# GNN + MoE + attention block on one core: LN(x) in three groups beside the edge-table conversion, and parameter loads placed in the gather

**Profile.** The page is one execution under the profiler, slowest core; times in us unless marked ns, Lnnn a source line. Parts: engine busy times, 40 slices in busy tenths (PEclk is TensorE's granted clock), DMA queues, the critical chain, the costliest instruction groups (busy, mean ns, idle before and its releaser), DMA issues.

```text
span 5129.4 us, 99767 instructions
## 1 busy us (share of the span) xinstructions
PE 3517.0 (69%) x16584; PEld 2463.6 (48%) x16585; DVE 3217.8 (63%) x10640; ACT 1570.7 (31%) x6173; POOL 3343.5 (65%) x3534
## 2 busy tenths in 40 slices
PE   2666666666666666779986666666666666665698
PEld 1444444444444444446664444544444444544357
DVE  5666666666666666773345666666666666666774
ACT  3110000000000000441234555555555555554232
POOL 3777777777777777003326777777777777776550
PEclk9887787888888877969997787777778777777898
DMA  5333333333333333000015555555555555554001
GB/s 163 104 104 105 105 104 104 104 104 103 104 104 104 105 104 103 15 17 1 0 34 156 161 160 159 163 160 158 160 162 157 158 164 159 162 160 130 0 0 50
DMA packets 218827, 560.54 MB, mean 109 GB/s; under 512 B 61555, under 2 KB 90485, under 8 KB 218430
## 3 DMA queue, kind: packets, MB, share of 16 engines
q0 software_dynamic: 151520, 417.33, 28.4%
q10 hardware_dynamic: 29952, 109.07, 6.1%
q1 hardware_dynamic: 36958, 30.73, 1.9%
HBM read 536.64 MB, written 20.26 MB: 109 GB/s over the span
## 4 chain that ended last, share of the span: by engine, by line
POOL 59%; issue 20%; PE 15%; DVE 3%; SPq 1%; DMA 1%; ACT 0%; DVEq 0%; POOLq 0%; ACTq 0%
POOL A L665 30%; POOL G L627 29%; PE PB L1741 3%; PE PB L1754 3%; PE PB L1941 2%; PE PB L1866 2%; PE PB L1873 2%; PE PB L1686 1%; PE PB L1778 1%; PE PB L1877 0%; POOL HST L689 0%; DVE XH L1200 0%; PE PB L1714 0%; DVE PB L872 0%; DVE BS L754 0%
## 5 line engine op out<-in xcount | busy, mean ns | idle before, releaser
L665 POOL DMA_INDIRECT A<-zTab,A x1564 | 1522.6, 974 | 542.9 <-issue 475.9
L627 POOL DMA_INDIRECT G<-hTab,A x1564 | 1493.2, 955 | 519.2 <-issue 476.1
L1644 PE MATMUL PB<-G,S 128*128 x3328 | 1211.3, 501 | 733.5 <-DVE A L829 303.9
L1644 PEld LDWEIGHTS PB<-G,S 128*128 128x128 f32 x3328 | 728.0, 242 | 919.0 <-issue 832.8
L1834 PE MATMUL PB<-G,w 128*128 128x260 f32 x1664 | 647.6, 527 | 476.6 <-DVE A L1153 204.4
L1546 ACT ACTIVATE G<-A,G 128x64 f32 x3328 | 816.9, 333 | 19.9 <-issue 11.2
L839 DVE TENSOR_TENSOR A<-A,PB 128x384 f32 x832 | 458.0, 550 | 572.8 <-PE PB L1646 571.2
L1834 PE MATMUL PB<-G,S 128*128 128x260 f32 x1664 | 597.1, 512 | 196.7 <-DVE G L1178 193.9
L827 DVE TENSOR_SCALAR S<-iota,DLS,WS 128x128 f32<-128x128 f32 x1664 | 594.1, 357 | 182.9 <-issue 85.1
L1834 PEld LDWEIGHTS PB<-G,w 128*128 128x128 f32 x1664 | 387.4, 254 | 613.9 <-DVE A L1153 286.4
L1357 ACT ACTIVATE DLS<-A 128x4 f32 (+1 forms) x416 | 85.4, 205 | 1792.2 <-PE PB L1646 1792.2
(11 more groups left out here) (332 smaller groups left out, 3693.4 us busy)
## 6 DMA issues: line engine op xcount, KB each, us to landing
rows<-dlTab ACTq DMA_DIRECT2D x104, 512.0 KB
HST<-dlTab ACTq DMA_DIRECT2D x104, 512.0 KB
G<-hTab,A POOLq DMA_INDIRECT x1564
A<-zTab,A POOLq DMA_INDIRECT x1564
zTab<-G SPq DMA_DIRECT2D x49, 130.0 KB, 1.9
hTab<-G SPq DMA_DIRECT2D x49, 128.0 KB, 1.7
XH<-in_x_dram SPq DMA_DIRECT2D x3, 2048.0 KB, 15.7
out_dram<-XH SPq DMA_DIRECT2D x48, 128.0 KB
```

What stands on the lines that cost most here:

```text
L627: pool.indirect_dma_start(GU[:, j * UB * SUB + c, :], None, hTab, bass.IndirectOffsetOnAxis(ap=SRCT[:, u * UB * SUB + c:u * UB * SUB + c + ...
L665: pool.indirect_dma_start(R2[:, j * UB * SUB + c, :], None, zTab, bass.IndirectOffsetOnAxis(ap=SRCT[:, u * UB * SUB + c:u * UB * SUB + c + ...
L1644: nc.tensor.matmul(PB[g][:, 0:D], S[:, g, b, :], G[:, ds(row + b * D, D)], start=(b == 0), stop=(b == SUB - 1))
```

**Starting point.**

| | before |
|---|---|
| time, median of 3 runs | 5131.91 us (5130.64 to 5141.9) |
| the profiled execution: time / span | 5131.21 us / 5129.4 us |
| mean granted TensorE clock | 0.818 |
| busy: TensorE / VectorE / ScalarE / GpSimd | 3517.0 / 3217.8 / 1570.7 / 3343.5 us |
| chain that ended last: GpSimd, issue, TensorE, VectorE | 59%, 20%, 15%, 3% |
| of it the first gather's indirect DMAs, the second's | 29%, 30% |

**Task.**

```python
deg = jnp.maximum(segment_sum(ones, dst, 6250), 1.0); n_norm = deg ** -0.5
h   = layernorm(x)                                   # row by row
agg = segment_sum(edge_weight[:, None] * h[src], dst)
y   = agg + eps_weight * h                           # then two linear layers with batchnorm
...
x   = x + L0_gnn                                     # L0_gnn itself ends in "+ h"
# behind it: a mixture-of-experts FFN, a graph attention (second gather), slice attention
```

**Change tried.** LN(x) is no longer written after the seven rounds but in three groups of tiles (0-15, 16-31, 32-48), after rounds 1, 3 and 5 (counted from 0). ScalarE writes it with one activation a tile (scale and bias per row) and SyncE stores two tiles with one DMA, the ring staying at eight tiles, which now lie in `rows4` and `HST`. VectorE writes eps times LN(x) into `YD` straight from x, after the last round. The degree column is cleared by ScalarE in two activations, early. Ten loads of parameters of the middle are issued after the first four units of the gather; the load of eps comes first of all.

```diff
+GROUP1 = (0, 16, 32, T)
+ZERO_HIGH = 19
-        HT = G[:, 2048:4096].rearrange("p (s d) -> p s d", d=D)
+        HT = [rows4[:, i, :] for i in range(4)] + [HST[:, i * D:(i + 1) * D] for i in range(4)]
+        HT2 = [rows4[:, 0:2, :], rows4[:, 2:4, :], *(HST[...] for i in range(2))]     # the same ring in pairs
 # SyncE
+            sp.dma_start(bnp[:, 4, 0:1], epsw...broadcast_to((P, 1))).then_inc(last_in, 16)
             sp.dma_start(lastI[:, :], dst...[:, :, BLK - 1]).then_inc(last_in, 16)
-            sp.dma_start(bnp[:, 4, 0:1], epsw...)
-            sp.dma_start(wr ...), (rt ...), (b1s ...), (b2s ...), (gbB ...) x2, (WZ ...) x2, (aB ...) x2
...
-            for j in range(GC):
+            def store_dl(j):
                 sp.wait_ge(tabf_ready, j + 1)
                 sp.dma_start(dlTab[j * P:(j + 1) * P, :], tf[:, j % 2, 0, :]).then_inc(dl_stored, 16)
                 if j + 2 < GC:
                     load_src(j + 2)
                 sp.wait_ge(dl_stored, 16 * (j + 1))
-            def store_h(t, j, i):
-                sp.wait_ge(h_ready, t + 1)
-                sp.dma_start(hTab[ds(t * P, P), :], HT[:, j, :]).then_inc(h_stored[j], 16)
-            over(sp, T, 8, store_h)
+            def store_h(g):
+                for p in range(GROUP1[g] // 2, (GROUP1[g + 1] + 1) // 2):
+                    n = min(2, T - 2 * p)
+                    sp.wait_ge(h_ready, 2 * p + n)
+                    sp.dma_start(hTab[2 * p * P:(2 * p + n) * P, :].rearrange("(a p) d -> p a d", p=P), HT2[p % 4][:, 0:n, :]).then_inc(h_stored[p % 4], 16)
+            for g in range(3):
+                store_dl(2 * g)
+                store_dl(2 * g + 1)
+                store_h(g)
+            store_dl(GC - 1)
+            def load_late():        # the ten loads taken out above
...
-            over(sp, BUNITS, RING, pass_on)
+            for u in range(RING):
+                pass_on(u, u, 0)
+            for p in range(4):
+                sp.wait_ge(h_stored[p], 16 * of_slot_n(p, 4, (T + 1) // 2))
+            load_late()
+            ...                     # the other units as before
 # GpSimd
-            pool.wait_ge(tab_dve, 4)
-            nc.gpsimd.memset(YD[:, :, 2, :], 0.0).then_inc(deg_zero, 1)
-            for j in range(8):
-                pool.wait_ge(h_stored[j], 16 * of_slot(j, 8))
-            pool.wait_ge(h_kept, T)
             pool.wait_ge(tab_kept, 3 * GC)
+            pool.wait_ge(dl_stored, 16 * GC)
+            for p in range(4):
+                pool.wait_ge(h_stored[p], 16 * of_slot_n(p, 4, (T + 1) // 2))
             for u in range(BUNITS):     # the gather
 # VectorE
-            dve.wait_ge(last_in, 16)
+            dve.wait_ge(last_in, 32)
...
-            row_stats()                 # all 49 tiles, then reciprocal, nmr, rs1
-            def norm(t, j, i):
-                if past(t, 8):
-                    dve.wait_ge(h_kept, t - 7)
-                    dve.wait_ge(h_stored[j], i * 16)
-                nc.vector.tensor_scalar(HT[:, j:j + 1, :], XH[:, ds(t, 1), :], MV[:, ds(t, 1), 0], RS[:, ds(t, 1)],
-                                        ALU.subtract, ALU.mult).then_inc(h_ready, 1)
-            dve.wait_ge(tab_turned, GC)
-            dve.wait_ge(dl_stored, 16 * GC)
-            over(dve, T, 8, norm)
+            for g in range(3):
+                lo, hi = GROUP1[g], GROUP1[g + 1]
+                mid = (lo + hi) // 2
+                stats1(lo, mid)
+                convert(2 * g)
+                stats1(mid, hi)
+                dve.wait_ge(dve_step, step.at)
+                row_stats(lo, hi)
+                convert(2 * g + 1)
+                offsets1(g)             # waits for the root; reciprocal, nmr, rs1 of the group
+            convert(GC - 1)
+            dve.wait_ge(rs1_ready, 3)
+            step(nc.vector.tensor_scalar(BS[:, :, 0], RS[:, :], bnp[:, 4, 0:1], None, ALU.mult))
+            step(nc.vector.tensor_scalar(BS[:, :, 3], nmr[:, :], bnp[:, 4, 0:1], None, ALU.mult))
+            def own(t, j, i):
+                nc.vector.tensor_scalar(YD[:, ds(t, 1), 0:2, :], XH[:, ds(t, 1), :]...,
+                                        BS[:, ds(t, 1), 0], BS[:, ds(t, 1), 3], ALU.mult, ALU.add).then_inc(h_kept, 1)
+            over(dve, T, 4, own)
             dve.wait_ge(h_kept, T)
 # ScalarE
-            for j in range(GC): ...     # the table copies
-            act.wait_ge(veps_ready, 1)
-            nc.scalar.sqrt(RS[:, :], RS[:, :]).then_inc(sqrt_ready, 1)
-            act.wait_ge(par_in, 16 * NPAR)
-            def keep_h(t, j, i):
-                wait_apart(act, h_ready, t + 1, act_turn)
-                nc.scalar.mul(YD[:, ds(t, 1), 0:2, :], HT[:, j, :]..., bnp[:, 4, 0:1]).then_inc(h_kept, 1)
-            over(act, T, 8, keep_h)
+            def norm(g):
+                act.wait_ge(rs1_ready, g + 1)
+                for t in range(GROUP1[g], GROUP1[g + 1]):
+                    if t >= 8 and t % 2 == 0:
+                        act.wait_ge(h_stored[t // 2 % 4], 16 * (t // 8))
+                    nc.scalar.activation(HT[t % 8], XH[:, t, :], ACT.Identity, bias=nmr[:, t:t + 1], scale=RS[:, t:t + 1]).then_inc(h_ready, 1)
+            act.wait_ge(consts_ready, 1)
+            clear(ZERO_HIGH, T)         # activation Copy with scale 0.0 into YD[:, lo:hi, 2, :]
+            act.wait_ge(tab_dve, 4)
+            clear(0, ZERO_HIGH)
+            for g in range(3):
+                tables(2 * g)
+                root(g)
+                tables(2 * g + 1)
+                norm(g)
+            tables(GC - 1)
```

More of the change, by code:

```diff
@@ L42 @@
 NU = UG * SUB
-NPAR = 17
+NPAR = 16
 NX = 8
@@ L244, in build @@
         gbB, aB = rows4[:, 0:2, :], rows4[:, 2:4, :]
+        HT = [rows4[:, i, :] for i in range(4)] + [HST[:, i * D:(i + 1) * D] for i in range(4)]
+        HT2 = [rows4[:, 0:2, :], rows4[:, 2:4, :], *(HST[:, i * 2 * D:(i + 1) * 2 * D].rearrange("p (a d) -> p a d", d=D) for i in range(2))]
         nmr = sb("nmr", [P, T])
@@ L330, in build @@
         h_ready = sem("h_ready")
-        h_stored = [sem(f"h_stored{i}") for i in range(8)]
+        h_stored = [sem(f"h_stored{i}") for i in range(4)]
         y_turned = sem("y_turned")
@@ L467, in _ @@
             xv = x[0:(T - 1) * P, :].rearrange("(t p) d -> p t d", p=P)
+            sp.dma_start(bnp[:, 4, 0:1], epsw.rearrange("(a b) -> a b", a=1).broadcast_to((P, 1))).then_inc(last_in, 16)
             sp.dma_start(lastI[:, :], dst.rearrange("(a b e) -> a b e", a=1, e=BLK)[:, :, BLK - 1]).then_inc(last_in, 16)
@@ L477, in _ @@
                 sp.dma_start(bnp[:, i, :], v.rearrange("(k p) -> p k", p=P)).then_inc(par_in, 16)
[L478 to L489, removed]
             sp.wait_ge(wbd_zero, 1)
@@ L504, in _ @@
                 sp.wait_ge(dl_stored, 16 * (j + 1))
-            def store_h(t, j, i):
-                sp.wait_ge(h_ready, t + 1)
-                sp.dma_start(hTab[ds(t * P, P), :], HT[:, j, :]).then_inc(h_stored[j], 16)
-            over(sp, T, 8, store_h)
+            def store_h(g):
[9 more added lines that the diff above has]
+            def load_late():
+                sp.dma_start(wr[:, :, :], Wr.rearrange("(k p) e -> p k e", p=P)).then_inc(par_in, 16)
+                sp.dma_start(rt[:, 0, :], br.rearrange("(a b) -> a b", a=1).broadcast_to((P, NX))).then_inc(par_in, 16)
+                sp.dma_start(b1s, b1).then_inc(par_in, 16)
+                sp.dma_start(b2s[:, :], b2).then_inc(par_in, 16)
+                sp.dma_start(gbB[:, 0, :], gamma.rearrange("(a b) -> a b", a=1).broadcast_to((P, D))).then_inc(par_in, 16)
+                sp.dma_start(gbB[:, 1, :], beta.rearrange("(a b) -> a b", a=1).broadcast_to((P, D))).then_inc(par_in, 16)
+                for k in range(KC):
+                    sp.dma_start(WZ[:, k, 0:D].rearrange("p (h o) -> p h o", h=GH), gW[:, k * P:(k + 1) * P, :].rearrange("h i o -> i h o")).then_inc(par_in, 16)
+                sp.dma_start(aB[:, 0, :], ga_src.rearrange("(a h) o -> a (h o)", a=1).broadcast_to((P, D))).then_inc(par_in, 16)
+                sp.dma_start(aB[:, 1, :], ga_dst.rearrange("(a h) o -> a (h o)", a=1).broadcast_to((P, D))).then_inc(par_in, 16)
             due = []
@@ L526, in pass_on @@
                     sp.sem_inc(slot_free, 1)
-            over(sp, BUNITS, RING, pass_on)
+            for u in range(RING):
[3 more added lines that the diff above has]
+            load_late()
+            with sp.Fori(1, BUNITS // RING) as i:
+                for j in range(RING):
+                    pass_on(i * RING + j, j, i)
+            for u in range(BUNITS // RING * RING, BUNITS):
+                pass_on(u, u % RING, u // RING)
             def store_z(t, j, i):
@@ L754, in stats, with convert @@
                 nc.vector.bn_stats(BS[:, ds(t, 1), :], XH[:, ds(t, 1), :]).then_inc(dve_step, 1)
-            for j in range(GC):
+            def convert(j):
                 s = j % 2
@@ L766, in _, with stats1 @@
                 nc.vector.tensor_copy(tf[:, s, 2, :], tg[:, s, 2, :]).then_inc(tabf_ready, 1)
```

(70 more changed lines are left out.)

**Effect.** Change in run time: -0.47%.

| | before | after |
|---|---|---|
| time, median of 5 runs each | 5131.91 us (5128.66 to 5141.9) | 5110.14 us (5102.62 to 5113.24) |
| ratio after / before | | 0.9953, 95% interval 0.9938 to 0.9967 |
| the profiled execution: time / span | 5131.21 / 5129.4 us | 5110.14 / 5108.3 us |
| first gather, first to last issue | 98.43 to 2066.7 us | 74.56 to 2042.6 us |

The kernel is 0.5% faster. The forecast was 5105 us with a range of 5095 to 5116, so the size is a little short and inside the range.

The account below looks back on a forecast made before the run. GpSimd's issue of indirect DMAs was taken to bound the first gather, so the gain is what its first issue moves: offsets near 58 us, then 2, 7, 4 and 0.7 us, near 72 us, 27 earlier; 5105 us, range 5095 to 5116.

Parts of the forecast that it names:

- The gather ends a fixed time after it starts: First gather: GpSimd's issue of indirect DMAs bounds it, 1562 issues in 1491.3 us, none waiting for a free slot.
- The change removes the clearing, beside which a conversion took 5.62 us: Before the first gather: GpSimd's clearing goes, beside which a conversion took 5.62 us.
- The last group's offsets are ready near 58 us: Before the first gather: from about 27 us, seven VectorE rounds take 23.4 us, three sets of statistics and offsets about 8.
- ScalarE writes 17 tiles at 0.41 us: Last group of LN(x): 0.41 us per 256-wide activation, estimated from 0.245 us at 64 wide, so 7 us.
- The sum as a whole: Prologue up to the first gather's first issue: it comes near 72 us, 27 us earlier than 98.43 us.
- the copy of a table: Before ScalarE writes the last 17 tiles: about 2 us, with TensorE's turn.
- the tail: Before the first issue: the last pair's store, the last destination table's store behind it and the waits add 4 us.
- the load of eps placed first: Start of the kernel: putting eps first costs 0.7 us.
- VectorE's own part delays the first one-hots, which the ring absorbs: Start of first gather: 49 tiles at 0.35 us, to about 78 us; four units, 20 us of issues, absorb the delay.
- the stall that would have eaten the gain: First gather: VectorE's part and ten late loads hold back slots, GpSimd stalls, 5132 us; within 0.2% had chance 0.05.
- The late loads fit between two units: First gather: the ten late loads fit between two of its units.
- 27 us were forecast: Whole kernel: first issue 27 us earlier, time 5105 us; faster by over 0.2% had chance 0.93.

**Why the prediction was right in direction and size, and which term was off.**

**The cause of the gain.** The kernel became 21.8 us faster (5131.91 to 5110.14 us) because the first gather starts 23.9 us earlier: its first issue came at 98.43 us before and at 74.56 us after. Runs with one part of the change put back or taken alone share this out. The largest part, about 11.6 us, is the overlap: with ScalarE writing LN(x) only behind the last table and SyncE storing it behind the last destination table, all else as changed, the gather started at 86.18 us and the kernel took 5119.54 us. About 5.6 us are GpSimd's memset: with only the clearing moved to ScalarE in the old kernel, the start came at 92.78 us. The remaining 6.6 us, 92.78 to 86.18, are the rest of the rewriting taken together, nearly all in the stretch in which LN(x) is written and stored (33.0 against 27.1 us). The shares depend on what is changed first, as the memset shows below.

**"The gather ends a fixed time after it starts."** Held. From first to last issue it took 1968.3 us before and 1968.0 us after, and 1967.1 to 1970.0 us over seven kernels whose starts lay between 71.95 and 98.43 us.

**"The change removes the clearing, beside which a conversion took 5.62 us."** Held for the old order: taken out alone it gave 5.65 us. It is not a fixed price, though. Put back into the changed kernel the memset stretched a 17-element instruction to 4.20 us and moved the start by only 2.0 us. VectorE had waited 3.3 us there for ScalarE's root, and the root itself came only 0.45 us later; the 2.0 us came through the sixth edge table, which VectorE now converted at 61.45 instead of 56.98 us and for which ScalarE waited 2.40 us ahead of its last tiles. By the Trainium skill, "SBUF — State Buffer", section "Who interferes with whom", a GpSimd instruction and a VectorE instruction in a 2-port mode, which `tensor_scalar` can enter, exclude each other for a whole instruction, while `tensor_tensor` collides only with a GpSimd instruction that reads SBUF. The traces agree: the TENSOR_SCALAR was held (4.20 us) and three TENSOR_TENSORs of 0.18 to 0.19 us, inside the same memset, were not.

**"The last group's offsets are ready near 58 us."** The offsets are the scale and bias of each row, without which ScalarE cannot write a tile. This is the term that failed: they came at 61.98 us. The sum took only VectorE's work, but VectorE waits for ScalarE's square root (6.1 us in all, 3.3 us for the last group), and ScalarE stands in order behind the group before it. That group in turn waited for free tiles of the ring, because SyncE's single queue had two destination tables ahead of the tile stores, and waited for the landing of each. With a ring of twelve tiles instead of eight, ScalarE's 3.1 us of waits for stores vanished, the offsets were ready at 58.39 us and the gather started at 71.95 us, where the forecast had put it (72 us).

**"ScalarE writes 17 tiles at 0.41 us."** Also too small: 0.49 us a tile and more, 8.6 instead of 7 us from the first of the 17 to the end of the last. The estimate was scaled from a 64-wide activation with one per-row operand at 0.245 us; this one has two, scale and bias. The kernel before has both forms at the same width, its multiplication by eps with one such operand and its adding of LN(x) to x with two (line, engine, operation, names, shape, count, busy us, mean ns, idle before it):

```profile
L1347 ACT ACTIVATE A<-G,bnp 128x256 f32 x40 | 19.5, 505 | 5.4 <-DVE G L799 3.5
L1364 ACT ACTIVATE XH<-XH,nmr,rs 128x256 f32<-128x256 f32 x4 | 2.4, 599 | 0.5
```

The second takes 94 ns more, and LN(x) in the changed kernel took 599 ns too in the median of the tiles in `rows4`. By the Trainium skill, "ScalarE: Activation LUTs", section "What ACT_TABLE_LOAD costs", each such operand adds about 93 ns. The two rows agree.

**The sum as a whole.** It had 58 us for the offsets, 2 us for the copy of a table, 7 us for the tiles, 4 us for the tail (the last stores and waits) and 0.7 us for the load of eps placed first: 72 us. Measured were 61.98, 0.75, 8.63 and 3.20 us: 74.56 us. The table took less because TensorE had turned most of it while ScalarE was still behind with the group before. With the ring of twelve the same parts were 58.39, 1.84, 8.5 and 3.2 us. That this sum met the forecast of 72 us is partly luck: tiles that were 1.5 us too cheap made up for a tail that was 0.8 us too dear and for the 0.7 us of eps.

**"VectorE's own part delays the first one-hots, which the ring absorbs."** The absorbing held, the time did not. eps times LN(x) was begun at 64.84 us and finished at 84.86 us, not 78: a tile took 0.41 us instead of 0.35, with a gap of 0.24 us ahead of every four from the seventeenth on. The first one-hot started at 85.57 us, 11 us after the first issue. GpSimd had one wait for a slot in this stretch, 0.4 us, so the stall that would have eaten the gain did not come.

**"The late loads fit between two units."** Held: the first gather with them took 1968.0 us, and 1968.4 us with the loads in front. But they did not need to be moved, since with the ten loads back in front the kernel took 5111.32 us and the gather started 1.4 us later.

**The size.** 27 us were forecast and 21.8 measured. The start accounts for 2.6 us of the difference between them. The middle stage, from the last issue of the first gather to the first of the second, took 2.9 us more after the change (646.0 and 648.9 us) with nearly equal busy times; the same stretch varied from 646.0 to 650.8 us over the seven kernels, with 650.8 us in one of the old order, so these runs do not show it to be the change's doing.

**What stays open.** The 6.6 us were not split further; the moved loads are at most a small part, as putting them back cost 1.4 us. In the kernel with only the clearing moved, SyncE took 30.8 us for 49 single stores, most of them in a loop, and waited only 2.0 us of it for tiles; with paired stores written out and no overlap it waited 13.9 us, and ScalarE at 0.49 us a tile set the pace. That SyncE's turn of 0.63 us a tile was the old bound is read from these two traces, not shown by a run that changes only the stores; VectorE and ScalarE, which waited 4.2 and 5.1 us for each other there, were only 3 us ahead of it at the end. Whether the ring of twelve is faster in the median was not measured: it had one run, 5103.52 us, and 5.0 of its 6.6 us lay in the last stretch, behind the second gather's first issue. The kernels with the memset put back and with the ring of twelve had one run each, so for them only the start of the gather is compared.

**What to carry to other kernels.**

When a long stage is paced by one engine's issue, what stands ahead of its first issue counts one for one. Here work placed beside it cost nothing that the runs show (1967.1 to 1970.0 us in all seven). So price a change to the prologue by the moment of that first issue. In the sum for that moment, follow every engine's queue in order: a short instruction such as a root for the next group stands behind all that its engine was given before it, waits for ring slots included. A collision's price belongs to a schedule, not to the instruction: the same memset cost 5.6 us where VectorE was on the path and 2.0 us where VectorE had 3.3 us to spare.

**What the runs showed of the hardware.**

- Beside GpSimd's memset of 6272 elements (5.34 us) a VectorE TENSOR_SCALAR was held until the memset ended whether it had 256 elements (5.62 us) or 17 (4.20 us); three TENSOR_TENSORs inside the same memset kept their 0.18 to 0.19 us.
- A store of one tile of 128x256 took SyncE 332 ns to issue (kernel before with the clearing moved) and one of two tiles 359 ns (kernel after), minimum of each. In the first SyncE took 0.63 us a tile over 49 stores, 40 of them in a loop, and waited 2.0 us for tiles in all, so nearly half of its turn was not the issue. Two tiles in one DMA, written out, cost hardly more than one to issue; their landing took 2.5 us in the median against 1.7, in these two kernels.
- In the kernel before, a ScalarE activation of 128x256 took 505 ns in the mean with one per-row operand and 599 ns with two.
